# The last four stages of an eight-layer transformer kernel in one block, a stream for each 128-token tile

## The chip, the cores and the metric

The kernel runs on 8 cores of one Trainium2 chip. Two cores share one of four batches of 512 tokens: both compute the first two thirds of the network for all 512 tokens, and in the last stages each computes its own 256 tokens (tiles 0 and 3, or 1 and 2, of 128 tokens each). Nothing passes between cores. The metric is the device time of the slowest core in microseconds. TensorE (PE), VectorE (DVE), ScalarE (ACT) and GpSimd (POOL) each run their own instructions in program order and wait for each other on semaphores.

## The reference, cut to what matters

Channels are 128, there are 16 heads. The part that matters is the last three of eight sublayers:

```python
def _L2_ffn_ref(x, ...):                       # 256 own tokens, 512 keys
    x = x + _attention(_rmsnorm(x, w_ln1), Wq, Wkva, Wkvb, Wo)   # latent attention, rope, causal
    residual = x
    xn = _rmsnorm(x, w_ln2)
    # 8 experts, the best 2 of softmax(xn @ Wgate + bias), weights renormalised, and a shared expert
    return residual + _moe(xn, ...)
def _L3_xattn_ref(Query, Key, Value, ...):     # 154 context tokens as keys
    scores = jnp.einsum('bhqd,bhkd->bhqk', q, k) / jnp.sqrt(jnp.float32(DK))
    attn = jax.nn.softmax(scores, axis=1)      # the softmax runs over the heads
    ...
def _L3_ffn_ref(lhs, rhs):                     # int8 product: a scale for each token and for each channel
    ...
x = x + _L2_ffn_ref(_layernorm(x, axis=-1), ...)
x = x + _L3_xattn_ref(_layernorm(x, axis=-1), ctx_1024, ctx_1024, ...)
x = x + _L3_ffn_ref(_layernorm(x, axis=-1), L3_ffn_rhs)
```

## The kernel before

The program is six phases, each one block with a barrier of all engines behind it: `phase_window`, `phase_middle`, then the four stages in question, `phase_latent_heads` (L871), `phase_experts` (L1232), `phase_over_heads` (L2412) and `phase_output` (L2645). `build` (L2809) lists them. Activations stand transposed, channels on partitions and tokens along the row, in `X`, `Y`, `Z` (512 tokens) and `X2`, `Y2`, `Z2` (the core's 256).

`phase_middle` (L1624) is driven by a text, `STEPS_middle`: one word for each step, with the PSUM bank behind `@`; `Plan` (L1557) assigns each kind of step to one engine, and each engine walks the words that are its own, in the text's order. Two streams of 256 tokens alternate in it. The four last stages are not written like that.

`phase_latent_heads`: all 512 tokens are normalised (`Norm`, L202: PE products, ln and exp on ACT); the own 256 are selected by two factors, `take_own` (L923); queries of both tiles ("slots") are projected, rotated (`rotate`, L929, on DVE) and split in bf16 terms, transposed by PE; keys are rotated by POOL. Then eight pairs of heads follow. A pair has three parts: 512 keys for the late tile of each head, and 256 keys for the early tile of both. `scores` (L953) makes three bf16 products for each, `most` (L1184) is DVE's masked minimum with its accumulator read (L1190), `exps` (L1069) is ACT's exp (L1077), `turn` (L962) has PE transpose the probabilities, `evict` copies them out, parts 0 and 1 by ACT (L1086), part 2 by DVE (L1199), and `values` (L977) multiplies by the values. `phase_experts`: root mean square again with ln/exp, the routing as a chain of small DVE instructions (`route_top`, L1477), gates with ACT's tanh, masks multiplied by POOL (L1293). `phase_over_heads`: units of 128 queries (two, and one for the 26 last keys of both); DVE takes the maximum over 16 heads (L2622) and subtracts it (L2627), ACT does exp (L2592), PE sums by products with the identity (L2512), DVE and POOL scale by the reciprocal (L2635, L2393), PE multiplies by the values (L2533). `phase_output`: normalise, quantise both tiles together, multiply, scale, add, store (L2675).

`keep_busy` (L150) issues products of 512 columns whose result nobody reads, the dummies (L153); `BUSY` (L29) says how many stand where.

## Time and profile before

Three runs took 424.54 to 425.37 us, median 425.17. The profile is of core 6, the slowest.

| | us |
| --- | --- |
| the profiled execution's own time | 424.82 |
| its span, first to last instruction (cores 418.2 to 423.0) | 423.0 |
| PE busy, matmul | 352.8 (83%) |
| PE weight loads | 213.8 (51%) |
| DVE busy | 267.2 (63%) |
| ACT busy | 183.8 (43%) |
| POOL busy | 101.2 (24%) |

Busy times are shares of the span. The granted clock is that of PE as a share of 2.4 GHz; 0.5 is 1.2 GHz. Times of rows are microseconds from the span's start, a bracket names the idle time of the engine before the row and what released it. A group's mean is in nanoseconds.

### The profile page before, as it was taken

What the parts mean: (1) busy time and instruction counts of PE and PEld (TensorE: products, weight loads), DVE (VectorE), ACT (ScalarE), POOL (GpSimd) and SP (SyncE); (2) the same over time, 40 slices, a digit from 0 to 9 for tenths busy, and PEclk for the clock granted to TensorE, in tenths of its full rate; (3) what the DMA queues carried; (4) which work ended last, traced back from release to release, by engine and by line L of the source; (5) the groups of instructions that cost most, each with busy time, mean ns of one, the idle gap of its engine ahead of it and who ended that gap; (6) DMA issues with size and microseconds to landing.
All of it is one profiled execution on the core that took longest, in us unless ns stands there. A gap on an engine that the chain in (4) does not pass through costs nothing. (4 is left out here: it accounts for less than half of the span.)

```text
span 423.0 us, 7482 instructions; the slowest of 8 cores (418.2 to 423.0 us)
## 1 busy us (share of the span) xinstructions
PE 352.8 (83%) x2729; PEld 213.8 (51%) x2729; DVE 267.2 (63%) x751; ACT 183.8 (43%) x417; POOL 101.2 (24%) x142
## 2 busy tenths in 40 slices
PE   4999637878999989998879978987799978889783
PEld 2634214854654558786534444443666635544341
DVE  1517999586899444544675797328987636349814
ACT  1226390147875821122455356634678613433101
POOL 1007836182044421201112111124000001301710
PEclk9999868698899999999999999999899999989965
DMA  5999100010000000000460000000000000000000
GB/s 129 221 301 255 30 1 0 2 31 4 0 2 2 3 2 0 2 1 0 116 171 31 0 2 2 2 0 2 2 0 2 2 0 2 1 2 0 2 0 13
DMA packets 15548, 14.11 MB, mean 33 GB/s; under 512 B 7931, under 2 KB 13080, under 8 KB 15192
## 3 DMA queue, kind: packets, MB, share of 16 engines
q1 hardware_dynamic: 15224, 13.54, 12.0%
q8 instruction: 22, 0.36, 0.4%
q14 instruction: 14, 0.11, 0.1%
q10 hardware_dynamic: 288, 0.10, 0.1%
HBM read 13.50 MB, written 0.13 MB: 32 GB/s over the span
## 5 line engine op out<-in xcount | busy, mean ns | idle before, releaser
L153 PE MATMUL P<-identb 128*128 128x512 bf16 x203 | 55.0, 422 | 7.6 <-DVE L0x_sc L824 7.2
L153 PEld LDWEIGHTS P<-identb 128*128 128x128 bf16 x203 | 20.7, 106 | 35.3 <-issue 18.3
L1901 PE MATMUL P<-mid_buf,arena 128*128 128x256 f32 x128 | 28.6, 380 | 1.3 <-DVE mid_ot L2306 1.3
L564 POOL TENSOR_TENSOR L0x_prod<-L0x_qs,L0x_kg 128x1536 f32<-128x1536 f32 x6 | 20.6, 3458 | 27.8 <-ACT L0x_qs L753 26.4
L1901 PEld LDWEIGHTS P<-mid_buf,arena 128*128 128x128 f32 x128 | 24.1, 190 | 5.0 <-DVE mid_ot L2306 1.5
L2301 DVE TENSOR_REDUCE mid_nm<-P 128x4 f32<-128x616 f32 x32 | 23.7, 785 | 1.6 <-PE P L1956 1.4
L2209 DVE TENSOR_REDUCE mid_nm<-P 128x2 f32<-128x768 f32 (+3 forms) x22 | 23.2, 1107 | 1.5 <-PE P L1821 1.5
L2063 ACT ACTIVATE mid_buf<-P 128x1024 f32<-128x1024 f32 x20 | 19.1, 1027 | 5.6 <-PE P L1837 3.6
L1077 ACT ACTIVATE L2f_prob<-P,L2f_nm 128x512 f32<-128x512 f32 (+1 forms) x32 | 17.7, 593 | 7.8 <-DVE L2f_nm L1190 7.6
L959 PE MATMUL P<-L2f_ks,L2f_qs 128*128 128x512 bf16 (+1 forms) x96 | 17.8, 327 | 3.2 <-DVE L2f_qs L1167 1.6
L567 DVE CUSTOM_DVE_ANT_0 L0x_prod<-P,L0x_kg 128x96 f32<-128x96 f32 x96 | 17.3, 253 | 4.3 <-ACT L0x_qs L753 3.6
L1190 DVE CUSTOM_DVE_ANT_0 P<-P,arena 128x512 f32<-128x512 f32 (+1 forms) x32 | 17.0, 577 | 4.1 <-PE P L959 4.1
L681 PE MATMUL P<-L0x_w,Y 128*128 128x512 f32 x24 | 14.9, 776 | 4.2 <-DVE L0x_sc L567 4.2
L1293 POOL TENSOR_TENSOR L2m_act<-L2m_act,L2m_me 128x256 f32<-128x256 f32 x4 | 2.9, 724 | 64.6 <-ACT L2m_me L1393 63.4
L2120 ACT ACTIVATE mid_buf<-P 128x1024 f32<-128x1024 f32 x16 | 15.7, 1026 | 2.9 <-PE P L1974 2.9
L1909 PE MATMUL P<-mid_buf,arena 128*128 128x256 f32 x64 | 14.7, 383 | 1.4 <-DVE mid_buf L2251 1.0
L959 PEld LDWEIGHTS P<-L2f_ks,L2f_qs 128*128 128x128 bf16 x96 | 8.6, 98 | 11.5 <-ACT L2f_prob L1077 5.6
L2081 ACT ACTIVATE mid_buf<-P 128x256 f32<-128x256 f32 x8 | 3.1, 382 | 26.0 <-PE P L1901 26.0
L2306 DVE STREAM_TRANSPOSE mid_ot<-P 128x512 f32<-128x512 f32 x12 | 8.6, 714 | 9.0 <-PE P L1997 8.5
L1764 POOL CAST mid_mq<-mid_nm 128x16 bf16<-128x16 f32 x12 | 2.4, 196 | 48.3 <-DVE mid_nm L2301 27.3
L1909 PEld LDWEIGHTS P<-mid_buf,arena 128*128 128x128 f32 x64 | 11.8, 190 | 3.3 <-DVE mid_buf L2251 1.3
L2108 ACT COPY mid_qs<-P 128x1024 bf16<-128x1024 bf16 x12 | 11.8, 1015 | 3.8 <-PE P L1936 3.7
(534 smaller groups left out, 834.7 us busy)
## 6 DMA issues: line engine op xcount, KB each, us to landing
arena<-in_L0m_w SPq DMA_DIRECT2D x1, 2048.0 KB, 11.7
arena<-in_L0m_w SPq DMA_DIRECT2D x1, 1024.0 KB, 15.0
L2m_w<-in_L2m_w SPq DMA_DIRECT2D x1, 640.0 KB, 5.7
L0x_on<-in_L0x_woh SPq DMA_DIRECT2D x1, 512.0 KB, 7.4
mid_vf<-in_L0f_va SPq DMA_DIRECT2D x1, 512.0 KB, 5.0
mid_maxsel<-in_maxsel SPq DMA_DIRECT2D x1, 320.0 KB, 3.1
arena<-in_L2m_w SPq DMA_DIRECT2D x1, 320.0 KB, 4.2
L0x_prod<-in_x SPq DMA_DIRECT2D x1, 256.0 KB, 3.2
```

What stands on the lines that cost most here:

```text
L153: nc.tensor.matmul(G["P"][:, bank, :].rearrange("p (n c) -> p n c", n=4), G["identb"][:], G["identb"][:].unsqueeze(1).to_broadcast([128, 4 ...
L564: ops.tensor_tensor(out[:], q, key.unsqueeze(1).to_broadcast([128, H, 96]), ALU.mult).then_inc(*S.prod_pool.up())
L567: m = ops.tensor_tensor_reduce(out=out[:, h, :], in0=q[:, h, :], in1=key, scale=1.0, scalar=0.0, op0=ALU.mult, op1=ALU.add, accum_out=sc[b ...
L959: m = mm(P[:, part, at:at + width], q[:, h, slot * 128:(slot + 1) * 128], k[:, 0:width], start=i == 0, stop=i == 2)
L1077: m = nc.scalar.activation(prob[pair % 3][:, part, at:at + width], P[:, part, at:at + width], ACT.Exp, bias=nm[:, h, slot:slot + 1], scale ...
L1190: ins = nc.vector.tensor_tensor_reduce(out=P[:, part, at:at + width], in0=P[:, part, at:at + width], in1=mask[:, 0:T] if slot else mask[:, ...
L1901: m = mm(P[:, bank, HALF * half:HALF * half + HALF], w1[:, e, half * 512 + h * 128:half * 512 + h * 128 + 128], hm[b][:, e], start=e == 0, ...
L1909: m = mm(P[:, bank, HALF * e:HALF * e + HALF], w2[:, 2 * h + e, i, :], gated[b][:, i], start=i == 0, stop=i == 3)
L2063: ops.activation(slot(b, n), P[:, bank:bank + 2, :], ACT.Exp).then_inc(*S.up(s))
L2120: ops.activation(prob[b][:, h, int(n[1])], P[:, bank:bank + 2, :], ACT.Exp).then_inc(*S.up(s))
L2209: ops.tensor_reduce(nm[b][:, t, first:first + 2 * many].rearrange("p (i e) -> p e i", e=2), P[:, bank:bank + 2, 0:many * width].rearrange( ...
L2301: ops.tensor_reduce(nm[b][:, t, 8 * h + 4 * pg:8 * h + 4 * pg + 4].rearrange("p (i e) -> p e i", e=2), P[:, bank:bank + 2, 0:2 * LK].rearr ...
```

## The change

The four stages become one function, `phase_tail`, with one block, driven by the text `STEPS_tail` and a `TailPlan` (a `Plan` with its own lists of engines and releases). The layers are called `l` (latent attention), `e` (experts), `o` (over heads) and `q` (output); the number behind is the tile, 0 or 1, whose 128 tokens form a stream of their own. No word of the text is a dummy.

Beside the order these things differ. The norm's factor is computed by DVE as an inverse square root by iteration (`rs`, 11 dependent steps in `l`, 8 elsewhere) from sums of squares of ACT; the norm's centring is folded into the weights, which POOL multiplies by the gain (`gn`) and PE centres (`pw`), ACT copies back (`cw`). Keys are multiplied and rotated by DVE (`kc`), split by POOL (`kp`), and put in place by ACT (`kh`). All transposed probabilities are copied out by ACT (`ce`). Tile 0 has two heads of 256 keys in one bank, tile 1 has two heads of 512 keys in two. Over heads a tile has three units, 64, 64 and a rest of 32 columns with four strips of keys; the sums over heads are a tree of additions on POOL (`sm`), all scaling is DVE's (`nr`). The output quantises and stores each tile by itself. The last table load of `phase_middle` goes, and tanh and exp come from one table loaded at the new block's start. The context's keys for `o` and the weights for `q` are prepared at the block's beginning.

```diff
+    def wide(self, step):
+        return step[0] in ("R", "U", "S") or step[:2] == ("n", "t")
...
-            ops.preload_act_table_set("natural_log_exp_and_others")
...
+STEPS_tail = """fo.l@7 xo.l.1 gr.e xo.l.0 ra.q@6 cfo.l kv.o@5 qb.q gn.l pw.o@7 cw.o xk.o
+    rd.q@6 kvv.o qc.q k1.o pw.l.1@7 k2.o kr1.o pw.l.0@0 cw.l.1 k3.o kr2.o n.l.0@7
+    cw.l.0 kk.l.1@6 sq.l.0 qn.l.0@0 rs.l.0 kk.l.0@5 qn.l.1@2 qe.l.0 dg.l.0 la.l.0 tw.l.0 tk.o.0@4
+    n.l.1@7 ck.o.0 rb.l.0@1 sq.l.1 tk.o.1@4 rs.l.1 ck.o.1 l1.l.0 la.l.1 dg.l.1 qe.l.1
+    kc.l.0 l3.l.0 rb.l.1@7 l2.l.0 kp.l.0 kc.l.1 l4.l.0 tq.l.0.00@5 kh.l.0 tq.l.0.10@4 l5.l.0
+    kp.l.1 cq.l.0.00 tw.l.1 tq.l.0.01@7 cq.l.0.10 tq.l.0.11@6 cq.l.0.01 kh.l.1 sc.l.0.1@7 l1.l.1 sc.l.0.2@5 mo.l.0.1
+    cq.l.0.11 sc.l.0.3@4 l2.l.1 l3.l.1 sc.l.0.0@6 ex.l.0.1 sc.l.0.5@3 mo.l.0.0 l4.l.1 tp.l.0.1@7 sc.l.0.6@2 mo.l.0.3
+    ex.l.0.0 tq.l.1.00@1 ce.l.0.1 l5.l.1 tp.l.0.0@6 ex.l.0.3 sc.l.0.4@7 mo.l.0.5 ce.l.0.0 tp.l.0.3@4 cq.l.1.00 mo.l.0.6
+    va.l.0.0@6 sc.l.0.7@0 ex.l.0.5 mo.l.0.4 tq.l.1.01@1 ce.l.0.3 tp.l.0.5@3 cq.l.1.01 mo.l.0.7 tq.l.1.10@4 ce.l.0.5 tq.l.1.11@1
+    mo.l.0.2 ex.l.0.7 cq.l.1.11 tp.l.0.7@3 ex.l.0.2 sc.l.1.0@0 cq.l.1.10 tp.l.0.2@5 mo.l.1.0 ex.l.0.4 ce.l.0.2 tp.l.0.4@7
+    ex.l.1.0 sc.l.1.1@4 ex.l.0.6 tp.l.1.0@0 mo.l.1.1 ce.l.0.4 va.l.0.1 ce.l.1.0 tp.l.0.6@7 va.l.0.2 ex.l.1.1 sc.l.1.3@0
+    ce.l.0.6 tp.l.1.1@4 mo.l.1.3 ce.l.0.7 va.l.0.3 ce.l.1.1 sc.l.1.2@2 v.l.0 ex.l.1.3 w.l.0 m.l.0 va.l.1.0@7
+    mo.l.1.2 tp.l.1.3@0 sc.l.1.5@4 tn.l.0 ex.l.1.2 o.l.0@6 ce.l.1.3 mo.l.1.5 tp.l.1.2@2 sc.l.1.4@0 ce.l.1.2 x.l.0
+    xy.e.0 ex.l.1.5 va.l.1.1 mo.l.1.4 sc.l.1.6@2 ex.l.1.4 tp.l.1.5@4 mo.l.1.6 n.e.0@6 ce.l.1.5 tp.l.1.4@0 sq.e.0
+    sc.l.1.7@4 ce.l.1.4 rs.e.0 ex.l.1.6 va.l.1.2 mo.l.1.7 dg.e.0 rb.e.0@1 tp.l.1.6@2 r1.e.0 ex.l.1.7 ce.l.1.6
+    tp.l.1.7@4 z.e.0 e2.e.0 ce.l.1.7 r2.e.0 G.e.0.0@6 G.e.0.2@3 T.e.0.0 va.l.1.3 A.e.0.0 tr.e.0@5 G.e.0.1@4
+    ch.e.0 v.l.1 mk.e.0@6 T.e.0.1 w.l.1 cme.e.0 A.e.0.1 m.l.1 mu.e.0.0 tn.l.1 T.e.0.2
+    A.e.0.2 o.l.1@7 mu.e.0.1 x.l.1 O.e.0@6 xy.e.1 n.e.1@7 x.e.0 sq.e.1 n.o.0@6 rs.e.1
+    sq.o.0 rs.o.0 dg.e.1 rb.e.1@5 r1.e.1 z.e.1 e2.e.1 r2.e.1 G.e.1.1@7 G.e.1.2@5 G.e.1.0@4
+    xq.o.0 h1.o.0 tr.e.1@6 sp.o.0 rp1.o.0 T.e.1.0 s5.o.0 rp2.o.0 A.e.1.0 ch.e.1 t1.o.0@3 mk.e.1@6
+    T.e.1.1 c1.o.0 A.e.1.1 T.e.1.2 sc.o.0.b@0 cme.e.1 A.e.1.2 sc.o.0.r@2 mu.e.1.1 to.o.0.b mu.e.1.0 ex.o.0.b
+    O.e.1@7 to.o.0.r sc.o.0.a@0 x.e.1 ex.o.0.r n.o.1@7 to.o.0.a sq.o.1 rs.o.1 ex.o.0.a sm.o.0.a
+    xq.o.1 h1.o.1 sp.o.1 rp1.o.1 s5.o.1 rp2.o.1 t1.o.1@7 nr.o.0.a c1.o.1 sc.o.1.a@0 sm.o.0.b va.o.0.a@7
+    to.o.1.a sc.o.1.r@2 nr.o.0.b ex.o.1.a sc.o.1.b@0 sm.o.1.a to.o.1.r va.o.0.b to.o.1.b ex.o.1.r sm.o.0.r
+    nr.o.0.r ex.o.1.b nr.o.1.a va.o.0.r sm.o.1.b nr.o.1.b va.o.1.a@6 on.o.0 o.o.0@7 x.o.0 va.o.1.b sm.o.1.r
+    n.q.0@7 sq.q.0 nr.o.1.r rs.q.0 va.o.1.r qa.q.0 tq.q.0@5 on.o.1 cq.q.0 o.o.1@6 pr.q.0@5 x.o.1
+    yr.q.0 n.q.1@6 sq.q.1 rs.q.1 qa.q.1 tq.q.1@7 cq.q.1 pr.q.1@7 yr.q.1""".split()
...
+    RELEASE = {"fo": "cfo", "pw": "cw", "ra": "qb", "rd": "qc", "kv": "kvv", "tk": "ck", "qn": "qe", "kk": "kc", "sc": "ex", "tp": "ce",
+               "tr": "ch", "mk": "cme", "G": "A", "t1": "c1", "tq": "cq", "pr": "yr", "o": "x", "O": "x"}
+    OWN = {("n", "l"): "la", ("n", "e"): "r1", ("n", "o"): "xq", ("n", "q"): "yr", ("rb", "l"): "kc", ("rb", "e"): "z", ("sc", "o"): "to"}
+    ENGINE = {"pe": "fo pw ra rd kv tk n qn tq kk rb sc tp va o tr mk G O t1 pr".split(),
+              "act": "cfo kh cw kr1 kr2 ck sq la qe l3 l4 cq ex ce e2 ch cme T rp1 rp2 c1 on".split(),
+              "dve": "qb qc xk kvv xo rs tw l1 l2 l5 kc mo v w tn x r1 r2 z A xq h1 sp s5 to nr qa yr".split(),
+              "pool": "gn gr k1 k2 k3 dg kp m mu xy sm".split()}
+
+    def wide(self, step):
+        return step[0] == "qn" or step[:2] in (("sc", "l"), ("tp", "l")) and step[2] == "1" or step[:3] == ("pw", "l", "0") or step[:2] == ("sc", "o")
+
+    def released_by(self, step):
+        if step[0] == "va":
+            return ("v" if step[1] == "l" else "on",) + step[1:3]
+        return (self.OWN.get(step[:2]) or self.RELEASE[step[0]],) + step[1:]
+
+
+PROBS, TURNED = (2, 2), (4, 4)
...
+            ops.memset(scaler[:], ROOT).then_inc(*made.up())
+            ops.tensor_copy(nwl[:, 0:128], G["centre"][:])
+            ops.tensor_copy(nwe[:, 0:128], G["ident"][:])
+            ops.tensor_copy(nwo[:, 0:128], G["centre"][:])
+            ops.tensor_copy(nwq[:, 0:128], G["centre"][:])
+            ops.tensor_copy(nwq[:, 128:256], G["ident"][:]).then_inc(*made.up())
+            ops.memset(kx[:, :, :, 48:64].rearrange("p k h c -> p (k h) c"), 0.0).then_inc(*cleared.up())
+            for b in range(2):
+                ops.memset(qx[b][:, :, :, :, 48:64].rearrange("p a h x c -> p (a h x) c"), 0.0).then_inc(*cleared.up())
+                ops.memset(hp[b][:], 0.0).then_inc(*cleared.up())
+            ops.memset(vo[:], 0.0).then_inc(*cleared.up())
...
+                if kind == "gn":
+                    pool.wait_ge(*S.done("cfo", L))
+                    flat = w[:].rearrange("p h c -> p (h c)")
+                    ops.tensor_scalar(flat, flat, gain[:, 0:1], None, ALU.mult)
+                    ops.tensor_scalar(wkk[:], wkk[:], gain[:, 0:1], None, ALU.mult).then_inc(*S.up(s))
...
+                elif kind == "kp":
+                    pool.wait_ge(*S.done("kc", L, s[2]))
+                    k, r, at = k32[b][:], kr[b][:], [ks[i][:, cols(b)] for i in range(3)]
+                    link(pool, ops.tensor_copy(at[1], k), pstep)
+                    link(pool, ops.tensor_tensor(r, k, at[1], ALU.subtract), pstep)
+                    link(pool, ops.tensor_copy(at[0], r), pstep)
+                    ops.tensor_tensor(at[2], r, at[0], ALU.subtract).then_inc(*S.up(s))
...
+                elif kind == "sm":
+                    pool.wait_ge(*S.done("ex", L, s[2], n))
+                    ex, q = exo[b][n], 32 if n == "r" else 64
+                    t = tree[b][:, :, 0:q]
+                    if n != "a":
+                        pool.wait_ge(*S.done("nr", L, s[2], {"b": "a", "r": "b"}[n]))
+                    link(pool, ops.tensor_tensor(t, ex[:, 0:8], ex[:, 8:16], ALU.add), pstep)
+                    link(pool, ops.tensor_tensor(t[:, 0:4], t[:, 0:4], t[:, 4:8], ALU.add), pstep)
+                    link(pool, ops.tensor_tensor(t[:, 0:2], t[:, 0:2], t[:, 2:4], ALU.add), pstep)
+                    ops.tensor_tensor(t[:, 0], t[:, 0], t[:, 1], ALU.add).then_inc(*S.up(s))
...
+                elif kind == "va":
+                    pe.wait_ge(*S.done("nr", L, s[2], n))
+                    if n == "a":
+                        pe.wait_ge(*S.done("kvv", L))
+                        S.take(pe, s)
+                    bank = S.bank["va", L, s[2], "a"]
+                    for strip in range(4) if n == "r" else "w":
+                        rows, kt = (slice(0, 128), 0) if strip == "w" else (slice(32 * strip, 32 * strip + 32), 1)
+                        at = slice(32 * strip, 32 * strip + 32) if n == "r" else slice(0, 64) if n == "a" else slice(64, 128)
+                        for i in range(4):
+                            for j in range(4):
+                                m = mm(P[32 * j:32 * j + 32, bank, at], vo[rows, kt, j, 32 * i:32 * i + 32],
+                                       exo[b][n][rows, (4 * j + i) // 2 + 8 * (i % 2), :], start=n == "a" and i == 0, stop=strip == 3 and i == 3)
+                        if strip != "w" and strip < 3:
+                            link(pe, m, strips)
...
+                elif kind == "ex" and L == "l":
+                    p, bank, width = int(n), S.bank["sc", L, s[2], n], TO * (b + 1)
+                    act.wait_ge(*S.done("mo", L, s[2], n))
+                    if p >= PROBS[b]:
+                        act.wait_ge(*S.done("tp", L, s[2], str(p - PROBS[b])))
+                    for e in range(2):
+                        src = P[:, bank + e, 0:width] if b else P[:, bank, TO * e:TO * e + TO]
+                        m = ops.activation(probs(b, p)[:, e, :], src, ACT.Exp, bias=nm[b][:, 2 * p + e:2 * p + e + 1], scale=-1.0)
+                    m.then_inc(*S.up(s))
+                elif kind == "ce":
+                    p, bank, width = int(n), S.bank["tp", L, s[2], n], TO * (b + 1)
+                    act.wait_ge(*S.done("tp", L, s[2], n))
+                    if p >= TURNED[b]:
+                        act.wait_ge(*S.done("va", L, s[2], str((p - TURNED[b]) // 2)))
+                    src = P[:, bank:bank + 2, :] if b else P[:, bank, :].rearrange("p (e t) -> p e t", e=2)
...
+                elif kind == "rs":
+                    many = 4 if L == "l" else 1
+                    v, y, a, c = (x[b][:, 0:many] for x in (v4, y4, a4, c4))
+                    dve.wait_ge(*S.done("sq", L, s[2]))
+                    if L == "l":
+                        ops.tensor_scalar(v[:, 0:2], ss[b][:, 0:2], 1 / 128, EPS, ALU.mult, ALU.add)
+                        link(dve, ops.tensor_scalar(v[:, 2:4], ss[b][:, 0:2], (1.0 + EPS) / 128, EPS * EPS, ALU.mult, ALU.add), vstep)
+                    else:
+                        link(dve, ops.tensor_scalar(v, ss[b][:, 0:1], 1 / 128, EPS, ALU.mult, ALU.add), vstep)
+                    link(dve, ops.tensor_scalar(y.bitcast(I32), v.bitcast(I32), -0.5, float(0x5F3759DF), ALU.mult, ALU.add), vstep)
+                    for k in range(2):
+                        link(dve, ops.tensor_tensor(a, y, y, ALU.mult), vstep)
+                        link(dve, ops.scalar_tensor_tensor(out=c, in0=a, scalar=(GROWN / 2) ** (2 * k), in1=v, op0=ALU.mult, op1=ALU.mult), vstep)
+                        m = ops.scalar_tensor_tensor(out=y, in0=c, scalar=-3.0, in1=y, op0=ALU.add, op1=ALU.mult)
+                        if k == 0 or L == "l":
+                            link(dve, m, vstep)
+                    if L == "l":
+                        kinds = y.rearrange("p (k t) -> p k t", t=2)
+                        link(dve, ops.tensor_scalar(so[b][:, 0:2], kinds[:, :, b], own[:, 0:1], None, ALU.mult), vstep)
+                        m = ops.scalar_tensor_tensor(out=so[b][:, 0:2], in0=kinds[:, :, 1 - b], scalar=own[:, 1:2], in1=so[b][:, 0:2], op0=ALU.mult, op1=ALU.add)
+                    m.then_inc(*S.up(s))
...
+                elif kind == "to":
+                    dve.wait_ge(*S.done("sc", L, s[2], n))
+                    bank, q = S.bank["sc", L, s[2], n], 32 if n == "r" else 64
+                    at = P[:, bank:bank + 2, 0:8 * q].rearrange("p e (s q) -> p e s q", q=q)
+                    link(dve, ops.tensor_reduce(topo[b][n], at.rearrange("p e s q -> p q e s"), AX.XY, ALU.max), vstep)
+                    ops.tensor_tensor(exo[b][n].rearrange("p (e s) q -> p e s q", e=2), at,
+                                      topo[b][n].unsqueeze(1).unsqueeze(1).to_broadcast([128, 2, 8, q]), ALU.subtract).then_inc(*S.up(s))
+                elif kind == "nr":
+                    q = 32 if n == "r" else 64
+                    dve.wait_ge(*S.done("sm", L, s[2], n))
+                    link(dve, ops.reciprocal(reco[b][n], tree[b][:, 0, 0:q]), vstep)
...
+                elif kind == "qa":
+                    dve.wait_ge(*S.done("rs", L, s[2]))
+                    at = qz[b]
+                    link(dve, ops.tensor_scalar(at, P[:, S.bank["n", L, s[2]], 0:128], y4[b][:, 0:1], ROOT, ALU.mult, ALU.mult), vstep)
+                    link(dve, ops.tensor_reduce(amax[b][:], at, AX.X, ALU.max, apply_absolute_value=True), vstep)
+                    link(dve, ops.tensor_scalar(sc[b][:], amax[b][:], 1e-12, 1.0 / 127.0, ALU.max, ALU.mult), vstep)
+                    link(dve, ops.reciprocal(inv[b][:], sc[b][:]), vstep)
+                    link(dve, ops.tensor_scalar(at, at, inv[b][:, 0:1], None, ALU.mult), vstep)
+                    link(dve, ops.tensor_scalar(at, at, ROUND, ROUND, ALU.add, ALU.subtract), vstep)
...
         phases = [phase_window(nc, G, D), phase_middle(nc, G, D),
-                  phase_latent_heads(nc, G, D), phase_experts(nc, G, D, "L2m"),
-                  phase_over_heads(nc, G, D), phase_output(nc, G, D)]
+                  phase_tail(nc, G, D)]
```

## Rows read from the trace of the kernel before

**Rows 1.** Windows by stage: length, busy of each engine, granted clock, DMA share, GB/s.

```profile
277.24:304.27 27.03, 20.67 (x134) 13.34 (x134) 19.35 (x30) 14.44 (x21) 6.91 (x5) 0.94 0.00 1
304.27:344.72 40.45, 36.71 (x333) 24.30 (x333) 28.65 (x88) 24.41 (x48) 0.00 (x0) 1.00 0.01 1
344.72:364.81 20.09, 16.49 (x67) 10.05 (x67) 9.09 (x37) 7.18 (x15) 3.55 (x5) 0.92 0.00 1
364.81:408.61 43.80, 37.37 (x336) 19.42 (x336) 26.06 (x36) 13.36 (x22) 12.05 (x4) 0.92 0.00 1
408.61:423.00 14.39, 6.14 (x19) 3.37 (x19) 5.60 (x20) 1.92 (x5) 0.00 (x0) 0.51 0.03 10
```

**Rows 2.** Timeline at two seams: start, duration, engine, line, tiles, idle before.

```profile
278.01 1.84 POOL L941 MEMSET L2f_qx<- 128x1024 bf16 x2 [2.52 <-POOLq L127]
...
344.30 0.42 DVE L1221 TENSOR_TENSOR Y<-P,Y 128x256 f32<-128x256 f32 x1 [1.22 <-PE P L1065]
345.72 0.42 ACT L1382 ACTIVATE L2m_sq<-Y 128x256 f32<-128x256 f32 x1 [6.86 <-PEq L127]
```

**Rows 3.** Groups by form of the tail: busy us, mean ns, idle before.

```profile
L153 PE MATMUL P<-identb 128*128 128x512 bf16 x108 | 30.4, 428 | 0.0
...
L1077 ACT ACTIVATE L2f_prob<-P,L2f_nm 128x512 f32<-128x512 f32 x16 | 11.0, 690 | 7.7 <-DVE L2f_nm L1190 7.6
...
L1086 ACT COPY L2f_turned<-P 128x512 f32<-128x512 f32 x16 | 9.3, 587 | 3.3 <-PE P L975 3.3
...
L1077 ACT ACTIVATE L2f_prob<-P,L2f_nm 128x256 f32<-128x256 f32 x16 | 6.9, 495 | 0.1
...
L1091 ACT COPY L2f_qs<-P 128x1024 bf16<-128x1024 bf16 x5 | 4.7, 1026 | 0.0
```

**Rows 4.** Groups by form, POOL, whole span.

```profile
L1733 POOL TENSOR_SCALAR mid_xq<-ident,mid_rs 128x128 f32<-128x128 f32 x4 | 2.4, 603 | 9.2 <-DVE mid_rs L2220 9.2
...
L1774 POOL TENSOR_SCALAR mid_buf<-mid_buf 128x510 f32<-128x510 f32 x2 | 1.8, 920 | 11.6 <-ACT mid_buf L2134 11.6
...
L2432 POOL MEMSET L3x_va<- 128x1280 f32 x1 | 1.2, 1164 | 4.0 <-SPq L2428 4.0
```

**Rows 5.** Groups by form, DVE, experts: one of the routing's small steps.

```profile
L1481 DVE TENSOR_TENSOR L2m_eq<-L2m_lg,L2m_mx 128x16 f32<-128x16 f32 x2 | 0.3, 174 | 0.1
```

**Rows 6.** Groups by form of the stage over heads, and POOL's product of 256.

```profile
L2622 DVE TENSOR_REDUCE L3x_top<-P 128x128 f32<-128x2048 f32 x3 | 6.8, 2271 | 6.2 <-PE P L2501 5.3 <-PE P L2498 0.9
...
L2627 DVE TENSOR_TENSOR L3x_exm<-P,L3x_top 128x1024 f32<-128x1024 f32 x4 | 4.7, 1219 | 0.1
...
L2393 POOL TENSOR_TENSOR L3x_exr<-L3x_exr,L3x_rec 128x2048 f32<-128x2048 f32 x1 | 4.5, 4534 | 23.2 <-DVE L3x_rec L2635 23.2
...
L2393 POOL TENSOR_TENSOR L3x_exm<-L3x_exm,L3x_rec 128x1024 f32<-128x1024 f32 x1 | 3.4, 3377 | 1.6 <-DVE L3x_rec L2635 1.6
...
L2635 DVE RECIPROCAL L3x_rec<-L3x_tot 128x128 f32<-128x128 f32 x3 | 2.9, 954 | 0.1
...
L1293 POOL TENSOR_TENSOR L2m_act<-L2m_act,L2m_me 128x256 f32<-128x256 f32 x4 | 2.9, 724 | 64.6 <-ACT L2m_me L1393 63.4 <-DVE L2m_act L1456 1.1
...
L2533 PE MATMUL P<-L3x_exr,L3x_va 32*32 32x128 f32 x64 | 2.2, 271 | 0.0
```

**Rows 7.** A window of the granted clock, and timeline rows at either level.

```profile
296.00:300.00 4.00, 3.27 (x33) 3.24 (x34) 3.92 (x7) 2.86 (x4) 0.00 (x0) 0.57 0.00 0
...
208.61 0.29 PE L1963 MATMUL P<-identb,mid_mq 128*128 128x128 bf16 x2 [0.45 <-POOL mid_mq L1767]
...
418.54 0.40 PE L2721 MATMUL P<-out_rq,out_qt 128*128 128x128 bf16 x2 [0.46 <-ACT out_qt L2749]
```

**Rows 8.** Timeline of DVE: the same subtraction with POOL's products and without.

```profile
290.49 1.91 DVE L1133 TENSOR_TENSOR L2f_qr<-L2f_q,L2f_qx 128x768 f32<-128x768 f32 x1
...
296.98 0.96 DVE L1133 TENSOR_TENSOR L2f_qr<-L2f_q,L2f_qx 128x768 f32<-128x768 f32 x1
```

**Rows 9.** Timeline: DVE's last instruction.

```profile
419.89 0.43 DVE L2799 TENSOR_TENSOR out_o<-out_yz,out_xt 128x256 f32<-128x256 f32 x1
```

1517 lines of the change are left out of this document (556 added, 961 removed).

## The prediction

> **What bounds the kernel now.** I read the table of windows with one stretch per stage first [rows 1], then the timeline at the seams [rows 2], the groups by form [rows 3, 5, 6], and the granted clock in short windows [rows 7]. The rows of the windows show that the changed part is 145.76 us long (277.24 to 423.00) in five stretches: 27.03 us until the first scores of the latent attention, 40.45 us of that attention, 20.09 us of experts, 43.80 us of the attention over heads, and 14.39 us of output. No engine bounds all of it. In the second stretch PE is busy 36.71 of 40.45 us, all of it real work; ACT has 24.41 and DVE 28.65. In the others PE looks busy too, but the 108 dummies are 30.4 us of that [rows 3]; what ends those stretches is one chain of short steps that passes from engine to engine. Three seams between blocks lie in the tail; the first costs 1.00 us from the last write of Y to the next block's first instruction (344.72 to 345.72) [rows 2], and the two others repeat the pattern. The profiled execution took 424.82 us for a span of 423.0, so 1.8 us lie around it; the runs' median, 425.17, is 0.35 us above it. I work in the span and subtract the difference from 425.17.
>
> **The change, stretch by stretch.** I walk the new order of steps, each engine strictly in its written order, with durations of rows; a step whose price no row has is called an estimate, and the small hand-offs of 0.02 to 0.05 are in the sums.
>
> *Prologue (27.03 us before).* POOL is the first long pole. It starts at 278.01 [rows 2]. Ahead of its first step it now has one memset of 128x1280 (1.16) [rows 4], two of 128x1024 (1.84 together) [rows 2], and a memset and five copies of 128x128, one memset of 512 and two of 128 bf16 elements; for these nine I estimate 0.3 each (their size is a tenth of the first, which leaves a fixed part), 2.8 in all with 0.1 more for the 512: 5.8 us. Then `gn` multiplies 768 and 272 columns: 510 columns took 0.92 (which gives 1.9 us), 128 columns took 0.60 (which would give 4.9) [rows 4]; I take 2.0, nearest to the wide row. So `gn` ends about 286.1, with 0.2 (estimated) for the small `gr` before it, and `pw`, `cw`, `n`, `sq` come behind it where the old kernel multiplied at 284.3. `rs.l` is 11 dependent DVE steps of 0.17 + 0.03 (2.2 us) [rows 5] where ACT took two, so the queries of tile 0 are copied out at 293.2; rotation 2.3; then DVE's order puts `rs.l.1` (which must wait for PE's `n.l.1` behind 1.6 us of idle), `l1`, `kc.l.0` (2.4), `l2` (0.96), `kc.l.1` (2.4) and `l5` (0.95) ahead; ACT follows with `kh` (1.4) and three copies of 1.0 each. First scores whose operands are complete: 309.5, against 304.27. **+5.2 us**, with bounds -1 (all POOL set-up hidden, and the two `kc` overlapped) and +9 (`gn` at the slow rate).
>
> *Latent attention (40.45 us before).* Columns of PE stay the same: 96 score matmuls, 96 transposes, about 3.75 us of PE for a pair of heads, 30 us in all. But no eviction is DVE's now. ACT gets, from 309.5 on: exps 11.0 + 6.9 = 17.9 us; evictions 8 x 0.59 for tile 0 and, by the copy of 1024 elements, 8 x 1.03 for tile 1, 12.9; query copies of tile 1 and the last of tile 0, 5 x 1.03, with the key halves (1.4, four copies of a quarter of the size) and the terms (2 x 0.8, three quarters of it), 8.2 [rows 3]; and 1.4 for the experts of tile 0. That is 40.4; copies that follow each other overlap a little (five that are 1.026 long had 4.7 us together, 0.07 less each), so 38.5 us. ACT was 60% busy here; it becomes the bound. At 88% (PE, the bound of before, held 91%) it ends at 353, so 43.5 us; then the last `va` 1.15, `v` 0.75, `w` 0.28, `m` on POOL 0.75, `tn` 0.48, `o` 0.66, `x` 0.32, 4.5 together. 48.1 us against 40.45: **+7.7**, with bounds +1 (ACT without a gap, minus part of the query copies) and +14 (a tile-1 pair at 3.4 us instead of 2.7).
>
> *Experts (20.09 before).* When X of tile 1 is there, tile 0 is past its routing. Tile 1: product 0.44, square 0.5, `rs` 1.6, and tile 0's next `rs` queued ahead of `r1`, 1.6; `r1` 14 steps of 0.205 = 2.9; `z` 0.3, `r2` 8 x 0.2 = 1.7; 1.4 of tile 0's query terms; the three `A` with two ops each (0.42) alternate with ACT's tanh and the mask copy, 3.7; `mu` 2 x 0.72; `O` ten records 1.5; `x` behind `to.o.0.b` and `to.o.0.r`, 1.0. With the two table loads gone (1.28 each, only the first ahead of a tanh) and a seam less it is 18.2: **-1.9**, bounds -5 and +2.
>
> *Over heads (43.80 before).* The unit of 128 queries becomes two of 64 and a rest of 32 for each tile. `to` of 64 queries: half of 2.27 and two halves of 1.22, with gaps 2.45; a rest 1.3 [rows 6]. The PE sums (24 matmuls) become POOL's tree of 512, 256, 128 and 64 elements: 256 took 0.72, so 1.45 + 0.72 + 0.36 + 0.2 and gaps make 3.0, a rest 1.7 (by the row of 2048 elements, 4.53, the first is 1.13) [rows 6]; `nr` is half of 0.95 and 1.22, 1.8 with the gap, a rest 1.0. DVE's queue for both tiles is 21 us and POOL's 15.4, and they alternate. Counting from x of tile 1: `n.o.1` to `c1.o.1` 7.2 us, behind `to.o.0.a`; `to.o.1.a` starts at 8.7 behind `nr.o.0.a`; `nr.o.0.b` ends at 13.8, `to.o.1.b` at 17.5, `nr.o.1.a` at 20.1, then `sm.o.1.b` 3.0, `nr` 1.8, `sm.o.1.r` 1.7, `nr` 1.0: 27.6; then the last 64 small matmuls (64 records of 128 columns took 2.2 us [rows 6]; these are 128 records of a quarter of the columns, so between 1.1 and 4.4; I take 2.3), copy, product, x 1.1: 31.0 us. DVE and POOL also hinder each other. A subtraction of DVE took 1.91 us beside POOL's products, and 0.96 without [rows 8]; and POOL's scaling of 1024 elements took 3.38 beside DVE's 1.22, where 2048 took 4.53 alone [rows 6]. I add 1.5, with bounds 0 and 6. 32.5 against 43.8: **-11.3**, bounds -16 and -5.
>
> *Output (14.39 before).* The preparation of the weights went into the prologue, the seam goes, and ln/exp are DVE steps: `n` 0.64, `sq` 0.5, `rs` 1.6, `qa` 7 steps 1.9, transpose, copy, product 0.9, `yr` 0.7, then the 2.7 us from the last DVE op to the end as before [rows 9]: 9.0. **-5.4**, bounds -7 and -4. The first tile's DMA is off the path.
>
> *No dummies.* They took PE only while it waited, so their time itself gives nothing; what they bought is the clock. It was granted at 0.57 in 296 to 300 [rows 7], after PE had stood idle while DVE split the queries, and at 0.51 over the output stretch, where PE works 6.14 of 14.39 us [rows 1]. At the low level (1.2 GHz) two bf16 products took 0.40 where two transposes of that size take 0.29 at the high one [rows 7]; f32 hops lose more. Fourteen PE hops stand on the path after the attention; at 0.15 each all low is 2.1, and I take half, **+1.0**, bounds 0 and +4 (also the first scores low, and the last matmuls).
>
> **Sum.** 5.2 + 7.7 - 1.9 - 11.3 - 5.4 + 1.0 = -4.7 us: a span of 418.3 and a median of 420.5.
>
> **A rule that speaks against it.** The Trainium skill, "SBUF — State Buffer", section "Who interferes with whom", says that DVE and GpSimd share one pair of ports under an exclusive lock; its reading of the diagram in that page adds that a DVE op with two SBUF inputs takes it against a GpSimd op. The trace agrees with it as far as [rows 6, 8] go. By that rule every `nr` and the two-input steps of `rs` would serialise with POOL's trees: the second rival below.
>
> **The rivals.** (a) *Slower: ACT and the banks in tile 1's half of the latent attention.* A pair of tile 1 holds a double bank for scores, minimum and exp, 1.3 + 1.3 + 1.3 plus hand-offs = 4.6 us, and another for transposes and eviction, 2.5; three double banks give 2.4 us a pair, just what ACT needs. Any DVE step in between (`r1` of tile 0 is 2.9 us long and stands in the same queue) stalls both. For: no slack on either. Against: four of the eight banks are also free for tile 0 at the start. At 0.7 us more per pair it is 8 x 0.7 = 5.6 more, 426.1; from 0.6 per pair on the kernel is slower. (b) *DVE and POOL take turns over heads.* DVE's two-input work there is 2 x 4.3 = 8.6 us; if half more than I took waits, 4 more: 424.5. (c) *The clock stays low* from the attention's end and through its start: 4 more, 424.5, near no change. (d) *The two streams really overlap*: POOL's set-up hidden (-4), ACT at 95% (-4), tile 0 ahead by half a stage so that DVE is never behind it (-3): 409.5. For it: outside the latent attention DVE was busy only 60 of 105 us [rows 1]. (e) That the change doesn't do what it says: no dummy stands in the new order, and the four blocks are one; I give it nothing.
>
> **Chances.** Forecast (417 to 424.3) 0.38; (d) and other better overlap, below 417, 0.28; (b) and (c), within 0.2% or so of 425.17 (0.85 us, about what a measurement can tell from no change), 0.08 same and 0.06 slower; (a) 0.20. So faster 0.66, same 0.08, slower 0.26. Range with one in ten out on each side: 408 to 431; the likeliest case's own range is 415 to 425.
>
> **What would show it.** First scores at 309 to 310 behind POOL's `gn` at 286; ACT over 80% busy from there to 353 and DVE under 65%; Y of tile 1 complete at 358; x of tile 1 over heads near 408.5; the clock at 0.5 in most windows behind the latent attention; the last DVE op 6 to 7 us after `x.o.1`. The forecast is wrong if the first scores come before 305, if tile 1's pairs take under 2.5 or over 3.3 us, or if the stretch over heads is under 29 or over 38 us.

## The result, and the profile after

The changed kernel took 426.73 us (median of five runs, 426.50 to 427.66) against 425.05 for the kernel before, measured beside it: ratio 1.0047, 95% interval 1.0034 to 1.0060. It is slower by 2 us, where I had forecast 4.7 us less. All ratios here leave out the executions of a second, slower state, in which one die shows a lower clock. The profiled execution took 426.73 us; the span of its slowest core was 424.9 (core 3; the others 420.2 to 423.8).

First the page of the changed kernel: busy time, share of the span and instructions of each engine, and the granted clock in 40 slices of the span, in tenths.

```profile
PE 332.7 (78%) x3063; PEld 214.6 (51%) x3063; DVE 273.2 (64%) x843; ACT 187.5 (44%) x441; POOL 121.2 (29%) x197
...
PEclk9999868797999999999989999987669999665555
```

PE's busy time fell by 20 us (the dummies' by 31, the rest rose), and the last six slices (64 us) are at 5 or 6 tenths. Each core's mean clock is 0.85 to 0.89. The windows by stage, in the columns of [rows 1], with the same five ends:

```profile
277.80:310.89 33.09, 22.08 (x112) 16.13 (x113) 20.44 (x62) 15.35 (x35) 21.20 (x33) 0.76 0.00 1
310.89:359.39 48.50, 43.46 (x455) 31.52 (x456) 30.83 (x113) 37.20 (x67) 3.98 (x8) 0.95 0.01 2
359.39:380.61 21.22, 13.33 (x155) 11.17 (x154) 14.25 (x56) 5.78 (x16) 2.46 (x4) 0.67 0.01 1
380.61:415.46 34.85, 16.50 (x507) 12.03 (x501) 24.99 (x52) 7.25 (x16) 14.91 (x24) 0.50 0.01 2
415.46:424.90 9.44, 1.75 (x4) 0.71 (x4) 4.14 (x20) 0.63 (x3) 0.00 (x0) 0.50 0.05 14
```

Against [rows 1] the prologue is 6.1 us longer (forecast 5.2), the latent attention 8.05 (7.7), the experts 1.1 longer (1.9 shorter was forecast), the attention over heads 8.95 shorter (11.3) and the output 4.95 shorter (5.4). The clock column tells the rest: 0.76 in the prologue where the kernel before had 0.94, and 0.67 and 0.50 in the experts and over heads where it had 0.92 and 0.92.

The same five stretches for every run, each the median over the eight cores of its profiled execution (us; starts and ends as in the windows; the output ends with the core's last instruction):

| kernel | prologue | latent | experts | over heads | output | sum | ratio to before, 95% |
| --- | --- | --- | --- | --- | --- | --- | --- |
| before | 27.0 | 40.5 | 20.1 | 43.1 | 14.2 | 144.8 | |
| changed | 33.9 | 48.8 | 19.7 | 34.7 | 9.4 | 146.5 | 1.0047 (1.0034-1.0060) |
| e1 dummies in all gaps | 31.2 | 47.9 | 18.0 | 34.2 | 10.4 | 141.6 | 0.9944 (0.9926-0.9962) |
| e2 in the prologue | 32.5 | 48.1 | 20.4 | 34.9 | 9.4 | 145.2 | 0.9999 (0.9989-1.0009) |
| e3 behind the attention | 33.2 | 48.6 | 18.0 | 33.9 | 9.3 | 143.0 | 1.0004 (0.9965-1.0042) |
| e4 before, no dummies | 27.0 | 40.7 | 21.2 | 45.9 | 14.1 | 148.8 | 1.0146 (1.0108-1.0184) |
| e5 own trees | 33.9 | 48.8 | 19.5 | 33.6 | 9.5 | 145.3 | 1.0036 (1.0019-1.0053) |
| e6 POOL memsets later | 33.3 | 48.4 | 20.2 | 34.9 | 9.5 | 146.2 | 1.0026 (1.0010-1.0043) |
| e7 diagonals on DVE | 34.2 | 48.0 | 20.9 | 34.8 | 9.4 | 147.4 | 1.0071 (1.0043-1.0099) |
| e8 evictions on DVE | 33.9 | 49.9 | 20.4 | 34.8 | 9.4 | 148.4 | 1.0098 (1.0064-1.0131) |
| e10 more on PE | 33.2 | 53.6 | 20.4 | 34.9 | 9.6 | 151.8 | 1.0182 (1.0160-1.0203) |
| e11 more on ACT | 33.2 | 50.7 | 20.3 | 34.9 | 9.4 | 148.5 | 1.0102 (1.0086-1.0119) |
| e9 combined | 33.0 | 48.1 | 18.0 | 33.4 | 9.5 | 141.9 | 0.9936 (0.9921-0.9951) |
| e12 e9, one tree | 33.1 | 48.1 | 18.0 | 33.6 | 9.7 | 142.4 | 0.9965 (0.9951-0.9980) |
| e13 dummies placed | 31.2 | 47.9 | 18.0 | 34.2 | 9.5 | 140.7 | 0.9907 (0.9886-0.9928) |
| e14 e13, POOL and ACT | 30.7 | 47.1 | 18.0 | 34.2 | 9.5 | 139.5 | 0.9902 (0.9881-0.9923) |
| e15 e14 and DVE's queue | 29.5 | 47.7 | 18.0 | 33.8 | 9.4 | 138.5 | 0.9851 (0.9832-0.9871) |
| e16 e15, one tree | 29.5 | 47.7 | 18.0 | 33.1 | 9.9 | 138.3 | 0.9848 (0.9826-0.9869) |

Where a run is compared with the changed kernel below, its ratio is divided by 1.0047 and multiplied by 425 us. A median hides what differs between cores: in the changed kernel the experts' stretch is 19.5 to 19.8 us on five cores and 21.2 on three. So a difference of a microsecond there, between kernels without dummies, does not by itself speak of the edit.

### The profile page after: what moved, and what is told of

Same layout as the page of the kernel before. It is cut to its first block and busy times, and to the rows that moved or that the text cites. A ratio compares the mean times of both kernels' runs of the same rounds, so it can differ in the third digit from the quotient of the medians.

```text
span 424.9 us, 8313 instructions; the slowest of 8 cores (420.2 to 424.9 us)
## 1 busy us (share of the span) xinstructions
PE 332.7 (78%) x3063; PEld 214.6 (51%) x3063; DVE 273.2 (64%) x843; ACT 187.5 (44%) x441; POOL 121.2 (29%) x197
## 5 line engine op out<-in xcount | busy, mean ns | idle before, releaser
L153 PE MATMUL P<-identb 128*128 128x512 bf16 x95 | 24.2, 409 | 7.8 <-DVE L0x_sc L824 7.3
L1279 PEld LDWEIGHTS P<-mid_buf,arena 128*128 128x128 f32 x128 | 24.1, 190 | 5.0 <-DVE mid_ot L1683 1.5
L2354 DVE CUSTOM_DVE_ANT_0 P<-P,arena 128x256 f32<-128x256 f32 (+1 forms) x32 | 17.1, 588 | 14.8 <-PE P L2036 14.8
L2036 PE MATMUL P<-tail_ks,tail_qs 128*128 128x256 bf16 (+1 forms) x96 | 19.7, 358 | 1.1 <-ACT tail_qs L2207 1.1
L153 PEld LDWEIGHTS P<-identb 128*128 128x128 bf16 x95 | 9.4, 103 | 21.5 <-issue 12.2
L2218 ACT ACTIVATE tail_work<-P,tail_nm 128x256 f32<-128x256 f32 (+1 forms) x32 | 16.9, 593 | 4.2 <-DVE tail_nm L2354 3.7
L2126 PE MATMUL P<-tail_work,tail_vo 32*32 32x32 f32 (+1 forms) x384 | 9.5, 264 | 9.5 <-DVE tail_work L2437 9.0
L2045 PE MATMUL P<-ident,tail_work 128*128 128x128 f32 x96 | 13.4, 275 | 2.3 <-ACT tail_work L2218 2.3
L2226 ACT COPY tail_work<-P 128x512 f32<-128x512 f32 (+1 forms) x16 | 12.8, 810 | 2.6 <-PE P L2045 2.5
L2036 PEld LDWEIGHTS P<-tail_ks,tail_qs 128*128 128x128 bf16 x96 | 9.9, 109 | 8.0 <-ACT tail_qs L2207 1.5
```

The costliest lines, as they stand in the source:

```text
L153: nc.tensor.matmul(G["P"][:, bank, :].rearrange("p (n c) -> p n c", n=4), G["identb"][:], G["identb"][:].unsqueeze(1).to_broadcast([128, 4 ...
L1279: m = mm(P[:, bank, HALF * half:HALF * half + HALF], w1[:, e, half * 512 + h * 128:half * 512 + h * 128 + 128], hm[b][:, e], start=e == 0, ...
L2036: m = mm(out, qs[b][q][:, 2 * p + e, :], ks[k][:, 0:width], start=i == 0, stop=i == 2)
L2045: m = turn(out, probs(b, p)[:, e, 128 * kt:128 * kt + 128], G["ident"][:])
L2218: m = ops.activation(probs(b, p)[:, e, :], src, ACT.Exp, bias=nm[b][:, 2 * p + e:2 * p + e + 1], scale=-1.0)
L2354: m = ops.tensor_tensor_reduce(out=at, in0=at, in1=mask[:, 0:T] if b else mask[:, T:T + TO], scale=-1.0, scalar=3.0e38, op0=ALU.add, op1=A ...
```

## The experiments

**What the clock is worth (e1 to e4).** e1 has 140 dummies in 18 places; e2 has the 35 of the four places ahead of the first scores, e3 the 105 of the 14 places behind the attention (the expected texts say 147 in 17 places and 112 in 13). The core of the edit (a word `dm.N.k@bank` issues N dummies; the text of steps is wrapped):

```diff
-    rd.q@6 kvv.o qc.q k1.o pw.l.1@7 ...
+    dm.10.0@3 rd.q@6 kvv.o qc.q k1.o dm.8.1@3 pw.l.1@7 ...
-    kc.l.0 l3.l.0 rb.l.1@7 ...
+    kc.l.0 l3.l.0 dm.12.2@3 rb.l.1@7 ...
-    ... z.e.1 e2.e.1 r2.e.1 G.e.1.1@7 G.e.1.2@5 G.e.1.0@4
+    ... z.e.1 e2.e.1 r2.e.1 dm.12.7@4 G.e.1.1@7 G.e.1.2@5 G.e.1.0@4
-    ... qa.q.1 tq.q.1@7 cq.q.1 ...
+    ... qa.q.1 dm.14.17@4 tq.q.1@7 cq.q.1 ...
```

> The changed kernel with 147 dummies of 512 columns (17 places) put where its PE stood idle for 0.7 us or more, each group filled to about 80% of the gap at 0.21 us a dummy. Clock theory: the low clock costs 8 to 9 us of chained PE work (for example 4.65 us for 20 f32 products of the experts where 12 took 1.60), so the time falls by 5 to 8 us, to 419 to 422 us, and the granted clock is above 0.9 in nearly all windows. The forecast's own term: the clock was worth 1.0 us, so 425.5 to 426. POOL and DVE theory (the chain's other engines hold everything): no change, 426 to 428, as the dummies only fill waits.

> The changed kernel with dummies only ahead of the first scores (35 dummies in 4 places). Clock theory: weight products, key broadcast and query transposes return to the high level, first scores 2 to 3 us earlier than the changed kernel's 310.9, and the first pairs of the attention a little faster: 423 to 424.5 us. Forecast's term: 0.3 us, 426.4. POOL theory (its products and set-up end the prologue): under 0.5 us, 426.2 or more.

> The changed kernel with dummies only behind the latent attention (112 dummies in 13 places). Clock theory: 20 expert products of tile 1 take 2.7 instead of 4.65 us, ten output products 1.3 instead of 2.5, the last 128 small products about 2.0 instead of 2.9: 3.5 to 5 us in all, 422 to 423.5 us. Forecast's term: 0.7 us, 426.0. DVE and POOL take turns theory: no change, 426.7.

> The kernel before with the 108 dummies of its last four stages left out and nothing else changed. Clock theory: this order has as many chained PE steps, so leaving them out costs 6 to 10 us, 431 to 435. Forecast's term: 1 to 2 us, 426 to 427. If the dummies cost as much as they give: 425.

Measured: e1 4.4 us faster than the changed kernel and 2.4 faster than the kernel before; e2 2.0 faster than the changed kernel, with the first scores 1.4 us earlier by the table. e3's ratio is wide (1.8 us faster, give or take 1.6: two of its executions took 428 us, the seven others 422.7 to 423.4), its stretches are 3.5 us shorter. The kernel before loses 6.2 us without its dummies, in the table 4.0 (2.8 over heads, 1.1 in the experts), for the profiled execution of e4 was its fastest. The clock theory holds in direction everywhere, in size for e4 (at the lower edge of its 6 to 10) and for e2's time; e1's 4.4 is under its 5 to 8, e3's 1.8 under its 3.5 to 5. The 1.0 us of my sum does not hold, in either kernel. The groups of PE in the experts' stretch of the changed kernel, core 3 (busy, mean ns of one):

```profile
L2083 PE MATMUL P<-Z,tail_w 128*128 128x128 f32 x20 | 4.6, 429 | 3.2 <-DVE Z L2401 3.2
L2090 PE MATMUL P<-tail_spare,arena 128*128 128x128 f32 x20 | 4.5, 403 | 1.4 <-POOL tail_spare L1914 1.3
```

and the same lines in e3, core 5:

```profile
L2090 PE MATMUL P<-tail_spare,arena 128*128 128x128 f32 x20 | 2.8, 285 | 0.3 <-POOL tail_spare L1914 0.2
L2083 PE MATMUL P<-Z,tail_w 128*128 128x128 f32 x20 | 2.5, 280 | 0.7 <-DVE Z L2401 0.7
```

The two groups of 20 records are 3.8 us of PE shorter, and the stretch is 3.2 us shorter on these two cores (21.2 to 18.0), 1.7 in the table (19.7 to 18.0). In e1 the output stretch grew by 0.9: there 14 dummies ran at the low level, took 5.28 us and ended behind the operand that they waited beside. Dummies pay only where they keep the clock up.

**Which engine bounds the latent attention (e8, e10, e11).** e8 gives DVE the evictions of tile 0's pairs 1, 3, 5 and 7; e10 and e11 add known work.

```diff
 e8:  -ce.l.0.1 (ACT)    +cd.l.0.1 (DVE, tensor_copy), and so for 3, 5, 7
 e10: +                            if i == 0:
      +                                mm(out, qs[b][q][:, 2 * p + e, :], ks[k][:, 0:width], start=True, stop=True)
 e11: +                    link(act, ops.copy(turns(b, p)[:, 0, 0:128], P[:, bank, 0:128]), astep)
                           ops.copy(turns(b, p), src).then_inc(*S.up(s))
```

> The changed kernel with the evictions of the turned probabilities of four of tile 0's eight pairs on DVE instead of ACT (2.4 us off ACT, 2.4 onto DVE). My forecast's theory (ACT bounds the latent attention): Y of tile 1 comes 2 us earlier, ratio near 1.000. PE theory (PE works 92% of 310.9 to 353.0, with 7 us of products of tile 0's experts and query transposes of tile 1 moved into that stretch, so ACT's load is covered): the time changes by under 0.7 us, ratio 1.003 to 1.0065.

> The changed kernel with each head's first score product issued twice (32 more products of 256 or 512 columns, 5.1 us more of PE work in the latent attention, the same output). PE theory (PE holds 92% of 310.9 to 353): Y of tile 1 comes 4 to 5 us later, ratio 1.013 to 1.017. ACT theory (my forecast's): PE has the room, under 1.5 us, ratio 1.0047 to 1.008. Both engines in turn (ACT in tile 0's half, PE in tile 1's): 2.5 to 3.5 us, nearly all of it behind Y of tile 0.

> The changed kernel with one more copy of 128 columns on ACT ahead of each of the 16 evictions of turned probabilities, waited for before the eviction (about 0.35 us each, 5.6 us more of ACT work, the same output). ACT theory (my forecast's): 4.5 to 5.5 us, ratio 1.015 to 1.018. PE theory: ACT has the room (it is 77% busy over the stretch), under 1.5 us, ratio 1.0047 to 1.008. Both in turn: 2 to 3 us, nearly all of it ahead of Y of tile 0, as ACT is 91% busy up to 328.9 and 68% behind it.

Measured against the changed kernel: e8 2.2 us slower, which neither theory had; e10 5.7 slower, for 5.6 us more of busy PE in the trace (5.1 expected); e11 2.3 slower, for 4.0 us more of busy ACT (5.6 expected). So PE is the bound of the stretch, and ACT's work counts in part. The windows of the stretch in two parts, until Y of tile 0 and from there to Y of tile 1; first the changed kernel:

```profile
310.89:341.39 30.50, 28.25 (x277) 20.30 (x277) 17.64 (x60) 25.56 (x47) 0.76 (x2) 0.93 0.01 2
...
341.39:359.38 17.99, 15.20 (x180) 11.21 (x179) 13.18 (x54) 11.64 (x21) 3.23 (x6) 1.00 0.01 1
```

e10:

```profile
310.91:345.73 34.82, 32.56 (x302) 23.04 (x303) 17.68 (x60) 25.69 (x47) 0.76 (x2) 0.92 0.01 2
...
345.73:364.93 19.20, 16.47 (x186) 11.79 (x185) 13.25 (x54) 11.63 (x21) 3.23 (x6) 1.00 0.01 1
```

e11:

```profile
311.94:344.11 32.17, 28.94 (x277) 20.29 (x278) 17.63 (x60) 28.24 (x58) 0.76 (x2) 0.93 0.00 2
...
344.11:362.55 18.44, 15.25 (x180) 11.19 (x179) 13.16 (x53) 12.96 (x26) 3.23 (x6) 1.00 0.01 2
```

In the first part e10's 4.31 us more of PE work make 4.32 us more of time, e11's 2.68 more of ACT work 1.67. In the second part 1.27 us more of PE work makes 1.21 us more of time, and 1.32 more of ACT work makes 0.45. Each of e11's copies also stands ahead of the eviction that its pair waits for, so its cost is not ACT's load alone. In e8 the attention is 1.0 us longer, and 0.8 lies in the experts' stretch. That e8 lost time in the attention fits a queue: its copies stand in DVE's order ahead of minima that PE's next scores need. I did not test that by itself.

**The prologue and the queues (e6, e7, e13 to e15).** e6 puts POOL's six memsets behind `gn`; e7 makes the three diagonals of a tile on DVE instead of POOL.

```diff
 e6:  -memsets of kx, qx, hp, vo ahead of the walk through POOL's steps
      +the same memsets behind gn's second product
 e7:  -dg.l.0 (POOL)     +dx.l.0 (DVE, the same three products), and so for tile 1
```

> The changed kernel with POOL's memsets of key, query, value and mask buffers (6 instructions, about 4 us) behind its first products gn instead of ahead of them. POOL theory: gn starts when ACT's copy of the folded weights ends (282 or earlier) and ends at 284.5 to 285.5 instead of 287.4, the first scores come 2 to 3 us earlier, ratio 0.998 to 1.000 against the changed kernel's 1.0047. Rival (the wait only moves: the memsets then stand ahead of the key terms k1 to k3 and of the diagonals): 1 us or less, ratio 1.002 to 1.005.

> The changed kernel with the three diagonal products of each tile in the prologue on DVE instead of POOL. In the changed kernel's trace POOL's three take 2.1 to 2.2 us and those of tile 1 are what PE waits for 3.3 us long. If they are on the path that sets the first scores: on DVE they take 0.6 us, first scores 1 to 1.5 us earlier, ratio 1.001 to 1.003. If DVE's own queue is the path there: no gain or up to 0.6 us slower, ratio 1.0047 to 1.006.

e6 was 0.9 us faster than the changed kernel, where POOL's theory wanted 2 to 3. e7 was 1.0 us slower, on the rival's side and beyond its 0.6, but only 0.4 of that lies in the prologue; that the work which left POOL's queue now stands ahead of the rotation in DVE's would explain it, and is not shown. `gn` ended 2.8 us earlier in e6, counted from the stretch's start. Where a part of that gain went, ACT's timeline in e6 shows (a bracket is the idle time before the row):

```profile
287.53 0.41 ACT L2164 COPY tail_kx<-tail_kx 128x256 bf16<-128x256 bf16 x1 [6.35 <-POOL tail_kx L1878]
...
288.15 0.36 ACT L2153 COPY arena<-P 128x256 f32<-128x256 f32 x1
```

The weight copy L2153 stands behind a key copy that waits for POOL's key terms, and these are now behind the memsets. The clock took another part. On three of e6's cores the prologue is 31.7 us, 2.2 less than the changed kernel's median, on the five others 33.3 to 33.4. All eight have that wait; behind it the first key products ran at the high level on the three and at the low one on the five (core 0 first, then core 1):

```profile
290.03 1.03 PE L2017 MATMUL P<-X,arena 128*128 128x256 f32 x4
...
289.80 1.91 PE L2017 MATMUL P<-X,arena 128*128 128x256 f32 x4
```

The combined kernel e9 (e1 without its last two groups of dummies, so 16 places, with e5, e6, and `o.o.1` ahead of `tq.q.0` on PE) and e12 (the same without e5) showed a second loss:

> The changed kernel with dummies in 15 of the 17 places (none in tile 1's last 8 us), POOL's memsets behind its first products, a tree of its own for each unit, and tile 1's output product over heads ahead of tile 0's last turn in PE's order. Sum of single gains against the changed kernel's 1.0047: dummies 4.3, too many dummies at the end 0.8, POOL 0.9, trees 0.5, order 1.1: 7.6 us, ratio 0.986 to 0.989. If the edits share one slack (POOL's memsets and the clock in the prologue; trees and dummies over heads): 5.5 us, ratio 0.990 to 0.993.

> The same as the combined kernel, but with the changed kernel's one tree per tile. Lock theory (trees that overlap DVE's two-input products wait for them): within 0.7 us of the combined kernel. Buffer theory: 2 us or more slower than it, as the clock no longer hides the wait.

e9 was 0.3 us faster than e1 by the ratios, and e12 0.9 slower than e1: far from the sum of the parts. e12 is 1.2 us slower than e9, between what the two theories on the trees expected (their intervals touch at 0.9951). PE's timeline in e9, its group of 12 dummies:

```profile
301.62 4.42 PE L153 MATMUL P<-identb 128*128 128x512 bf16 x12 [2.28 <-ACT tail_spare L2188]
```

Their bank came free only with a query copy-out; PE idled for 2.28 us, the clock fell, and the dummies themselves took 0.37 us each and held up the key broadcast behind them. e13 puts 15 of them in a bank that is free from the start of the gap (and the five of the next place in the same bank), with the memsets back in their place. e14 adds e6 again, moves ACT's key copies behind its weight copies, and has four dummies fewer in the first two places. e15 adds one step of DVE:

```diff
 e13: -dm.12.2@3 rb.l.1@7                 +dm.15.2@0 rb.l.1@7
 e14: -kr1.o pw.l.0@0 cw.l.1 k3.o kr2.o n.l.0@7 cw.l.0 kk.l.1@6 sq.l.0
      +pw.l.0@0 cw.l.1 k3.o n.l.0@7 cw.l.0 kk.l.1@6 sq.l.0 kr1.o kr2.o
 e15: -rd.q@6 kvv.o qc.q ... qn.l.0@0 rs.l.0
      +rd.q@6 qc.q ... qn.l.0@0 kvv.o rs.l.0
```

> The combined kernel with POOL's memsets back ahead of gn, and with the dummies ahead of tile 1's diagonal product (now 15) in a bank that is free from the start of PE's idle time; in the combined kernel they waited 2.28 us for a query copy-out and then took 4.42 us for 12 at the low clock. Placement theory: those 15 take 3.3 us, first scores at 30 us or less behind the fold instead of 32.2, ratio 0.988 to 0.991. POOL theory (the prologue's end is set by POOL's products, and dummies change nothing there): as the combined kernel, 0.993.

> e13 with POOL's memsets behind gn and ACT's key copies (which wait for POOL's key terms, now behind the memsets) behind its weight copies and squares instead of ahead of them. In-order theory (the memsets' gain of 3 us at gn was lost to ACT's queue, where the weight copy stood behind a key copy that waited for POOL): first scores 2 to 3 us earlier than e13, ratio 0.982 to 0.986. Rival (the chain behind gn has other waits, such as the terms of the keys that PE turns ahead of tile 1's sums): under 0.7 us of gain.

> e14 with DVE's value copy (which waits for POOL's last memset) behind the copy that gives PE the bank of the key products back, and ahead of tile 0's sums. In-order theory: PE's 1.76 us of idle time ahead of the key products go, first scores 1.3 to 1.7 us earlier than e14's 29.9 behind the fold, ratio 0.985 to 0.988. Rival (tile 0's sums on DVE or the key terms are as late): first scores within 0.4 us of e14, ratio 0.989 to 0.991.

e13: its 15 dummies took 3.41 us on all eight cores, less than e9's 12 (4.07 to 5.30), the prologue is 1.8 us shorter than e9's, ratio 0.9907. As expected.

```profile
298.04 3.41 PE L153 MATMUL P<-identb 128*128 128x512 bf16 x15
```

But e13 differs from e9 in two things, and e1, with the memsets ahead too and its 12 dummies in the late bank, has the same prologue in the table. In e1 the same group, behind the same 2.28 us of idle time, ran at the high level on five cores and took about 4.3 us on the three others:

```profile
301.45 2.76 PE L153 MATMUL P<-identb 128*128 128x512 bf16 x12 [2.28 <-ACT tail_spare L2188]
```

Those five have a prologue of 31.1 to 31.2 us, as all of e13's, the three 32.4 to 32.5. So the place of the dummies is worth 1.3 us on a core where the clock falls, and nothing where it does not; the other 0.5 us between e9 and e13 goes with the memsets.

e14 gained 0.5 us in the prologue and nothing that the ratio shows: a miss for the in-order theory as I had put it, on ACT alone. PE's timeline in e14 named the next queue, and in e15 the idle time is gone:

```profile
289.89 1.10 PE L2017 MATMUL P<-X,arena 128*128 128x256 f32 x4 [1.76 <-DVE tail_rsb L2279]
```

```profile
287.88 1.03 PE L2017 MATMUL P<-X,arena 128*128 128x256 f32 x4
```

DVE's copy L2279, which gives PE's bank back, stood behind the value copy that waits for POOL's last memset. With the value copy behind it, e15 is 2.2 us faster than e14 by the ratios (0.9851 against 0.9902, and their intervals do not meet), and its prologue 1.2 us shorter, just under the 1.3 to 1.7 expected; the rest of the 2.2 has no cause shown. e15 and e16 are the best kernels of this study: 6.4 us faster than the kernel before and 8.4 faster than the changed one.

**The trees over heads (e5, e16).**

```diff
-                    t = tree[b][:, :, 0:q]
-                    if n != "a":
-                        pool.wait_ge(*S.done("nr", L, s[2], {"b": "a", "r": "b"}[n]))
+                    t = trees[b][n]
```

> The changed kernel with a place of its own for each unit's tree of sums in the attention over heads (one tree per tile before), so that the sums of units b and r no longer wait until DVE has read those of the unit before. Buffer theory: in the changed kernel's trace the sums of tile 1's unit b start at 402.8, behind nr of unit a, though their exponentials ended at 399.8, and those of unit r at 407.8, behind nr of unit b; without the wait the two trees run back to back from 399.8 to 404.5, and x over heads of tile 1 comes 4 us earlier: ratio to the kernel before 0.994 to 0.997. Lock theory (POOL's adds and DVE's two-input steps take turns, so that overlapping them gains nothing): under 1 us of gain, ratio 1.003 to 1.005, and POOL's first adds of 512 elements take over 1.6 us each instead of 1.27.

> e15 with the changed kernel's one tree per tile. Buffer theory: 1.2 us slower than e15, as between the two combined kernels. Lock theory (DVE's and POOL's two-input steps take turns, and what a freed buffer gains depends on how they happen to meet): anything from 0.8 us faster to 0.8 us slower, with single POOL adds of 128 elements at 1.3 us instead of 0.45 wherever they meet a DVE product.

e5 against the changed kernel: 0.5 us, not told apart; e15 and e16 (with and without own trees) are equal. Buffer theory falls, though e9 and e12 differ by 1.2 us. Rows of e5's timeline show why, first POOL's adds, then DVE's products of the same time:

```profile
386.37 0.46 POOL L1926 TENSOR_TENSOR tail_tree<-tail_tree 128x128 f32<-128x128 f32 x1
...
389.32 1.31 POOL L1926 TENSOR_TENSOR tail_spare<-tail_spare 128x128 f32<-128x128 f32 x1
...
400.54 1.26 POOL L1924 TENSOR_TENSOR tail_spare<-tail_work 128x512 f32<-128x512 f32 x1
```

```profile
389.08 1.24 DVE L2437 TENSOR_TENSOR tail_work<-tail_work,tail_reco 128x1024 f32<-128x1024 f32 x1
...
400.87 1.48 DVE L2437 TENSOR_TENSOR tail_work<-tail_work,tail_reco 128x512 f32<-128x512 f32 x1
```

The add of 128 elements takes 0.46 us alone and 1.31 when DVE's product started 0.24 before it; it ends at 390.63, 0.31 behind the product's end. DVE's product of 512 elements (0.69 alone) starts inside POOL's add of 1.26 us and takes 1.48: the one that comes second waits for the other's whole instruction. So trees that run beside the products gain little or nothing. By the Trainium skill, "SBUF — State Buffer", section "Who interferes with whom", a DVE instruction with two SBUF inputs and a GpSimd instruction that reads SBUF take turns so; these rows agree.

## Why the prediction was wrong, step by step

The direction was wrong; 426.73 lies inside the range of 408 to 431.

- *No dummies, +1.0 (bounds 0 and +4)*: the step that failed. I took fourteen hops at half of 0.15 us, from a bf16 pair [rows 7]. The low level also covered trains of f32 products and the prologue, which has no term of its own in my sum. From e1 to the changed kernel the first four stretches differ by 2.7, 0.9, 1.7 and 0.5 us, 5.8 in all; the times differ by 4.4, as e1's surplus dummies cost 0.9 in the output. In my list this is rival (c), priced at 4 and given, with (b), 0.14. [Rows 1, 7] showed the risk: 0.57 with dummies around it, and 108 of them in the part.
- *Prologue, +5.2*: the changed kernel has +6.1 (+6.8 over the cores), e1 +4.1. `gn` ends at 287.40, 1.3 behind the forecast: its 768 and 272 columns took 2.24 and 0.96 where I had 2.0 for both, POOL's set-up 5.4 where I had 5.8. The size nearly held, in part by luck: the clock took 2.7 us that I had not in it, and I had too much elsewhere. I walked each engine's written order, but did not see what two steps of it cost: a key copy on ACT and a value copy on DVE, both waiting for POOL, stood ahead of copies that PE needed. Between e13 and e15, which move them and the memsets, the prologue is 1.7 us shorter.
- *Latent attention, +7.7*: the size held (+8.05), the mechanism did not. "ACT is the bound" was read from ACT's own load, and ACT was 82% busy until 353, DVE 61%, as I had written; but PE was at 92%. I also took all of PE's 36.71 us there for real work; 2.1 of them were dummies, as the groups of the kernel before over 304.27 to 344.72 show:

```profile
L153 PE MATMUL P<-identb 128*128 128x512 bf16 x9 | 2.1, 380 | 0.0
```

  So PE's real work grew from 34.6 to 43.5 us. Its groups show what moved into the stretch: 20 products of tile 0's experts 2.7 us, the turned queries of tile 1 2.4, routing and other small products of the experts about 2, besides 1.5 us more for the 48 score products of 256 columns (8.1 us, 6.6 before), partly at the low clock. That e10 made the stretch longer by as much as it added to PE fits this; no run takes the moved work out again. I had written "columns of PE stay the same", which is true of the scores and transposes alone. The right size came from a wrong sum, by luck.
- *Experts, -1.9*: +1.1 on this core, -0.5 over the cores, and -2.1 in e1 with the clock high. The step was right, but for the clock.
- *Over heads, -11.3*: -8.95 on this core, -8.4 over the cores, -8.9 in e1. The clock is 0.5 us of the miss; the largest piece is the way from x of tile 1 to its turned queries, 7.2 us in my walk and 9.5 in the trace. There a step of the inverse square root, of one element a row, took a microsecond too long beside POOL's add:

```profile
384.61 1.18 DVE L2312 SCALAR_TENSOR_TENSOR tail_y<-tail_c,tail_y 128x1 f32<-128x1 f32 x1
...
384.52 1.26 POOL L1924 TENSOR_TENSOR tail_tree<-tail_work 128x512 f32<-128x512 f32 x1 [6.79 <-ACT tail_work L2254]
```

  The same step takes 0.16 otherwise, and this one ends with POOL's add. PE's small products of the last unit took 2.87 where I had 2.3.

- *Output, -5.4*: -4.95; the last DVE step ends 7.0 us behind x of tile 1, as forecast (6 to 7).
- *What would show it*: the first scores came at 310.89 (309 to 310), Y of tile 1 at 359.4 (358), x over heads of tile 1 at 415.5 (408.5); the middle part ended 0.56 us later on this core than on that of [rows 1]. The clock was at 0.5 in most windows behind the attention, as I had written; I only priced it too low.

Without the clock's term my five stretches sum to -5.7 us. e1's stretches, with the output as without surplus dummies (9.4), sum to 140.7 against 144.8: -4.1. The changed kernel's sum is 5.8 above that, for which I had 1.0. So the forecast failed mostly on the one line that had only a pair of short bf16 products under it. Of the rivals, (c) came: its 4 us on top of my 1.0 make 5.0 where the stretches show 5.8. (a), ACT and the banks, did not show: the attention kept its forecast size, and ACT was not its bound.

**Still open.** What the turns of DVE and POOL cost over heads in all: the rows show about 1 us on the path in each place, but no run takes them away by themselves. With the clock high the stretch is 33.1 to 34.2 us in eight kernels against the forecast 32.5; that it varies by 1 us with how the two engines happen to meet is a reading of rows, not a test. Why e8 lost 2.2 us was not tested, nor where e15's gain beyond the prologue comes from. Why the clock falls behind the same 2.28 us of idle time on some cores of e1 and not on others is open.

## What to carry to other kernels

Price an idle PE before taking its dummies away: look at the clock column, count every PE instruction that would run at the lower level on the path (trains of f32 products first), and take their durations from rows at that level; leaving dummies out cost 6.2 us in the kernel before and 4.4 in the changed one. Issue a dummy when the gap begins, in a bank that is free then, and leave it out where it would itself run at the low level, as e1's last group did. When a step is made earlier and little comes of it, read on every engine what stands in front of the next step in its written order; here one word moved (e15) took 1.2 us out of the prologue, more than twice the 0.5 that POOL's products, ending 3 us earlier, had given in e14.

## What the runs showed of the hardware that I had not expected

- Behind the same 2.28 us of idle PE a group of 12 dummies ran at the high level on five cores of e1 and one of e2 (2.76 us, 0.23 each), and took 4.1 to 5.3 us on the others and on all of e9 and e12. Issued at the start of such a gap, 15 took 3.41 us (0.23 each) on all eight cores of e13 to e16.
- POOL holds up DVE's one-input steps too: in the changed kernel a scalar step of 128x128 beside POOL's memsets took 2.14 us, ending 0.08 behind the last of them, and 0.52 in e6, where the memsets come later. A memset reads nothing. First the two rows of the changed kernel, then those of e6:

```profile
281.87 2.14 DVE L2272 TENSOR_SCALAR tail_rt<-tail_rt 128x128 f32<-128x128 f32 x1
...
282.77 1.16 POOL L1864 MEMSET tail_vo<- 128x1280 f32 x1
...
280.83 0.52 DVE L2272 TENSOR_SCALAR tail_rt<-tail_rt 128x128 f32<-128x128 f32 x1
...
280.37 2.20 POOL L1866 TENSOR_SCALAR arena<-arena 128x768 f32<-128x768 f32 x1 [0.82 <-ACT arena L2148]
```

  By the Trainium skill, "SBUF — State Buffer", section "Who interferes with whom", a DVE step in one of its 2-port modes, which `tensor_scalar` can enter, contends with GpSimd, and the one that issues second is blocked for the other's whole instruction. The first pair of rows agrees with that; the second does not, for there the step began 0.46 us into POOL's product and ended 1.2 us before it.
- ACT's load can be 82% of a stretch (up to 353 us) and still have room: 4.0 us more of it cost 2.3.
